# One kernel, eight cores: three norms in token halves, one of them begun inside the feed-forward

### What does this kernel compute?

```python
def _layernorm(x, axis=-1, eps=1e-05):
    m = jnp.mean(x, axis=axis, keepdims=True)
    v = jnp.var(x, axis=axis, keepdims=True)
    return (x - m) / jnp.sqrt(v + eps)

h = _L0_tok_ref(...)
h = h + _L0_attn_ref(_layernorm(h), ...)
h = h + _L0_ffn_ref(_layernorm(h), ...)     # norm 1, feed-forward: fp4 gate, up, silu, down
h = h + _L1_attn_ref(_layernorm(h), ...)    # norm 3, second attention; 16 heads of 64
h = h + _L1_ffn_ref(_layernorm(h), ...)     # norm 4, tower of 6 layers

def _L1_attn_ref(x, w_qkv, b_qkv, w_out, b_out, ln_gamma, ln_beta):
    xn = (x - mu) * jax.lax.rsqrt(var + EPS) * ln_gamma + ln_beta
    q, k, v = heads(jnp.split(xn @ w_qkv + b_qkv, 3, axis=-1))
    att = jax.nn.softmax(jnp.einsum('bhqd,bhkd->bhqk', q, k) * 64 ** -0.5, axis=-1)
    return out(jnp.einsum('bhqk,bhkd->bhqd', att, v)) @ w_out + b_out
```

### What does the change do?

Norms 1, 3 and 4 are made of a new class that goes by token halves: one operation covers both feature blocks of 128 tokens, and the two halves follow each other through the engines. Norm 3's first half is begun in the feed-forward while its second half is being rounded: the residual of the first half is added by an identity matmul into the down-projection's bank (`hold`) and copied by ScalarE, and its centring is done by TensorE too (`by_pe`). The second half of norm 3 runs inside the attention, beside projections of the first half; two head pairs are projected in halves, and the values of the first half come earlier. The lists of the second attention are put in another order on every engine. Feed-forward and attention share PSUM banks. The warming matmuls of norms 3 and 4 and two fills in the feed-forward go, the transposes of two weight blocks move behind those of x, and the tower starts when the first half of norm 4 is there.

```diff
...
+class HalfNorm:
+    def __init__(self, shared, src, dst, ready, mean_ps, stat_ps, gamma=None, beta=None, twice=False, by_pe=()):
...
+    def done(self, t):
+        return (self.scaled, self.first + t + 1) if self.gamma is None else (self.normed, self.first_affine + KD * (t + 1))
+    def of(self, x, t):
+        return x[:, :, 1 + t * P:1 + (t + 1) * P]
+    def spread_over(self, bank):
+        return bank.unsqueeze(1).broadcast_to([P, KD, P])
+    def centred_of(self, t):
+        return self.mean_ps[t][:, 0:KD * P].rearrange("p (k n) -> p k n", k=KD) if t in self.by_pe else self.of(self.dst, t)
+    def mean(self, pe, t):
+        for sem, value in self.ready(t):
+            pe.wait_ge(sem, value)
+        if t in self.by_pe:
+            for k in range(KD):
+                bank = self.mean_ps[t][:, k * P:(k + 1) * P]
+                pe.matmul(bank, self.c["ident"][:, :], self.of(self.src, t)[:, k, :], start=(k == 0), stop=False, skip_group_check=True)
+                for other in range(KD):
+                    mm = pe.matmul(bank, self.c["minus"][:, :], self.of(self.src, t)[:, other, :], start=False, stop=(other == KD - 1), skip_group_check=True)
+            mm.then_inc(self.centred, 1)
+        else:
+            for k in range(KD):
+                mm = pe.matmul(self.mean_ps[t][:, 0:P], self.c["ones"][:, :], self.of(self.src, t)[:, k, :], start=(k == 0), stop=(k == KD - 1))
+            mm.then_inc(self.mean_ready, 1)
+    def centre(self, dve, t):
+        dve.wait_ge(self.mean_ready, self.first_mean + t + 1 - len([x for x in self.by_pe if x < t]))
+        dve.tensor_tensor(self.of(self.dst, t), self.of(self.src, t), self.spread_over(self.mean_ps[t][:, 0:P]), ALU.subtract).then_inc(self.centred, 1)
+    def square(self, act, t):
+        act.wait_ge(self.centred, self.first + t + 1)
+        act.activation(self.sq[:, :, t * P:(t + 1) * P], self.centred_of(t), ACT.Square).then_inc(self.squared, 1)
+    def keep_centre(self, act, t):
+        act.wait_ge(self.centred, self.first + t + 1)
+        act.activation(self.of(self.dst, t), self.centred_of(t), ACT.Copy).then_inc(self.centre_kept, 1)
+    def variance(self, pe, t):
+        pe.wait_ge(self.squared, self.first + t + 1)
+        for k in range(KD):
+            mm = pe.matmul(self.stat_ps[t][:, 0:VAR_COLS], self.sq[:, k, t * P:(t + 1) * P], self.c["ones"][:, 0:VAR_COLS],
+                           start=(k == 0), stop=(k == KD - 1), skip_group_check=True)
+        mm.then_inc(self.var_ready, 1)
+    def keep_variance(self, dve, t):
+        dve.wait_ge(self.var_ready, self.first + t + 1)
...
+    def power(self, pool, t):
+        pool.wait_ge(self.var_kept, self.first + t + 1)
+        pool.tensor_tensor(self.rstd[:, t:t + 1], self.var[:, t:t + 1], self.c["expo"][:, 0:1], ALU.pow).then_inc(self.rstd_ready, 1)
+    def spread(self, pe, t):
+        pe.wait_ge(self.rstd_ready, self.first + t + 1)
+        pe.matmul(self.stat_ps[t][:, P:2 * P], self.rstd[:, t:t + 1].broadcast_to([P, P]), self.c["ident"][:, :], start=True, stop=True).then_inc(self.spread_ready, 1)
+    def scale(self, dve, t):
+        dve.wait_ge(self.spread_ready, self.first + t + 1)
+        if t in self.by_pe:
+            dve.wait_ge(self.centre_kept, 1)
+        dve.tensor_tensor(self.of(self.dst, t), self.of(self.dst, t), self.spread_over(self.stat_ps[t][:, P:2 * P]), ALU.mult).then_inc(self.scaled, 1)
+    def affine(self, act, t):
+        act.wait_ge(self.scaled, self.first + t + 1)
+        for k in range(KD):
+            x = self.of(self.dst, t)[:, k, :]
+            act.activation(x, x, ACT.Identity, bias=self.beta[:, k:k + 1], scale=self.gamma[:, k:k + 1]).then_inc(self.normed, 1)
...
-def wide_attention(nc, name, after, src, res, w_in, w_out, ident, mask, scale, bias_qk, bias_v, bias_out, loads):
+def wide_attention(nc, name, after, norm, src, res, w_in, w_out, ident, mask, scale, bias_qk, bias_v, bias_out, loads, loads_after, gu_ps, x_ps, h_ps):
...
-    proj_ps, score_ps, pt_ps = ph.psum("proj_ps", [P, 2, BANK]), ph.psum("score_ps", [P, 2, BANK]), ph.psum("pt_ps", [P, 2, BANK])
-    val_ps, acc_ps = ph.psum("val_ps", [P, BANK]), ph.psum("acc_ps", [P, KD, S])
+    proj_ps, score_ps, pt_ps = h_ps, gu_ps[:, 2:4, :], [x_ps[:, 0, :], gu_ps[:, 0, :]]
+    val_ps, acc_ps = x_ps[:, 1, :], gu_ps[:, 1, :].rearrange("p (m n) -> p m n", m=KD)
...
-    order = [0, 1, (0, 0), (1, 0), 2, 3, (0, 1), 4, (1, 1), 5, 6, 7]
+    order = [(0, 0), (0, 1), 0, 1, 2, 3, 4, (1, 0), 5, (1, 1), 6, 7]
     nth = {x: n for n, x in enumerate(order)}
-    homes = {0: proj_ps[:, 0, :], 1: proj_ps[:, 1, :], (0, 0): pt_ps[:, 0, :], (1, 0): pt_ps[:, 1, :]}
+    homes = {(0, 0): pt_ps[0], (0, 1): pt_ps[1], 0: proj_ps[:, 0, :], 1: proj_ps[:, 1, :]}
     homes.update({x: proj_ps[:, n % 2, :] for n, x in enumerate(order[4:])})
-    bank_free = {x: (n + 1 if n < 2 else n + 3) for n, x in enumerate(order[4:])}
+    bank_free = {x: n + 3 for n, x in enumerate(order[4:])}
 
...
+        def project_half(x, t):
+            for s in range(2):
+                for k in range(KD):
+                    mm = pe.matmul(homes[x][:, s * S + t * P:s * S + (t + 1) * P], w_in[:, k, s * INNER + x * P:s * INNER + (x + 1) * P],
+                                   tokens(src, k)[:, t * P:(t + 1) * P], start=(k == 0), stop=(k == KD - 1))
+            if t == QT - 1:
+                mm.then_inc(proj_full, 1)
+
+        def project_v(half, k):
+            at = 2 * INNER + half * BANK
+            mm = pe.matmul(homes[0, half], tokens(src, k)[:, 0:P], w_in[:, k, at:at + BANK], start=(k == 0), stop=(k == KD - 1))
+            if k == KD - 1:
+                mm.then_inc(proj_full, 1)
+
         begin(pe, after)
-        project(0); project(1); project(2); scores(0); project(3); project(4); scores(1); turn_probs(0, 0); project(5); project(6)
-        turn_probs(0, 1); turn_probs(1, 0); project(7); scores(2); values(0); project(8); project(9); turn_probs(1, 1)
-        turn_probs(2, 0); scores(3); turn_probs(2, 1); project(10); values(1); scores(4); turn_probs(3, 0); project(11); values(2)
-        scores(5); project_out(0); turn_probs(3, 1); turn_probs(4, 0); scores(6); values(3); project_out(1); turn_probs(4, 1)
-        turn_probs(5, 0); project_out(2); turn_probs(5, 1); values(4); scores(7); values(5); turn_probs(6, 0); turn_probs(6, 1)
-        project_out(3); project_out(4); turn_probs(7, 0); values(6); turn_probs(7, 1); project_out(5); values(7); project_out(6)
-        project_out(7)
+        pe.wait_ge(*norm.done(0))
+        project_half(0, 0)
+        norm.mean(pe, 1)
+        project_half(1, 0)
+        project_v(0, 0)
+        norm.variance(pe, 1)
+        project_v(0, 1)
+        norm.spread(pe, 1)
+        project_v(1, 0); project_v(1, 1)
+        pe.wait_ge(*norm.done(1))
+        project_half(0, 1); project_half(1, 1)
+        scores(0); project(4); scores(1); project(5); project(6); project(7); scores(2); turn_probs(0, 0); turn_probs(0, 1)
+        project(8); turn_probs(1, 0); project(9); scores(3); turn_probs(1, 1); values(0); scores(4); turn_probs(2, 0)
...
+        norm.affine(act, 0)
+        norm.square(act, 1)
+        norm.affine(act, 1)
...
+            for t in range(QT):
+                for m in range(KD):
+                    r = tokens(res, m)[:, t * P:(t + 1) * P]
+                    dve.scalar_tensor_tensor(r, acc_ps[:, m, t * P:(t + 1) * P], bias_out[:, m:m + 1], r, ALU.add, ALU.add).then_inc(added, 1)
...
+        norm.centre(dve, 1)
+        norm.keep_variance(dve, 1)
+        keep(0)
+        norm.scale(dve, 1)
+        keep(1)
...
+    def level_step(self, dve):
+        step = self.step_next
+        cols = self.chunk(self.dve_next)
+        if step == 0:
+            dve.wait_ge(self.magnitudes, self.dve_next + 1)
+        wait(dve, self.level_steps, Quantiser.ROUNDS * self.dve_next + step)
+        Quantiser.round(dve, step, self.scaled_raw[:, cols], self.level[:, 0:cols.stop - cols.start], self.above_of(self.dve_next)).then_inc(self.level_steps, 1)
+        self.step_next = (step + 1) % Quantiser.ROUNDS
+        self.dve_next += self.step_next == 0
+
...
-                                   start=(t == 0 and m == 0), stop=(t == QFT - 1), skip_group_check=True)
+                                   start=(n == 1 and t == 0 and m == 0), stop=(t == QFT - 1), skip_group_check=True)
...
+        def hold(n):
+            for m in range(KD):
+                pe.matmul(x_ps[:, n, m * P:(m + 1) * P], ident[:, :], tokens(src, m)[:, n * P:(n + 1) * P], start=(m == 0), stop=False, skip_group_check=True)
+
         begin(pe, after)
-        norm.mean(pe)
+        norm.mean(pe, 0)
+        norm.mean(pe, 1)
         turn_weights(0, 2)
-        norm.variance(pe)
+        norm.variance(pe, 0)
+        norm.variance(pe, 1)
         turn_weights(2, 4)
-        fill(gu_ps[:, 3, 0:S], 1)
-        norm.spread(pe)
-        turn_weights(4, n_gate)
+        norm.spread(pe, 0)
+        norm.spread(pe, 1)
```

(128 more changed lines are left out.)

106 lines of the change are left out of this document (51 added, 55 removed).

### What did one profiled run look like?

The page is one execution under the profiler, slowest core; times in us unless marked ns, Lnnn a source line. Parts: engine busy times, 40 slices in busy tenths (PEclk is TensorE's granted clock), DMA queues, the critical chain, the costliest instruction groups (busy, mean ns, idle before and its releaser), DMA issues.

```text
span 540.6 us, 11995 instructions; the slowest of 8 cores (536.6 to 540.6 us)
## 1 busy us (share of the span) xinstructions
PE 518.1 (96%) x4360; PEld 396.2 (73%) x4360; DVE 365.6 (68%) x1247; ACT 318.2 (59%) x965; POOL 175.1 (32%) x208
## 2 busy tenths in 40 slices
PE   9978788899998999999999999999999999999996
PEld 7766557666664579856996579866897579965896
DVE  4597688266736983589636984489735994389833
ACT  2188544155742696358852797448952788447952
POOL 1343310100005731258114741157123751066200
PEclk9997999999999999999999999999999999999999
DMA  7980000260002208040460408131370407123000
GB/s 205 340 267 2 1 1 1 78 235 2 1 0 111 85 21 309 14 167 21 141 201 1 168 22 280 62 144 44 110 233 2 167 21 260 73 86 102 21 1 21
DMA packets 15640, 54.34 MB, mean 101 GB/s; under 512 B 9681, under 2 KB 10706, under 8 KB 13022
## 3 DMA queue, kind: packets, MB, share of 16 engines
q1 hardware_dynamic: 15259, 52.97, 29.6%
q10 hardware_dynamic: 323, 0.61, 0.4%
HBM read 50.17 MB, written 0.26 MB: 93 GB/s over the span
## 4 chain that ended last, share of the span: by engine, by line
PE 83%; DVE 8%; DMA 4%; ACT 1%; issue 1%; POOL 1%; SPq 0%; DVEq 0%; POOLq 0%; ACTq 0%
PE lay_proj_ps L827 6%; PE lay_proj_ps L839 6%; PE lay_turn_ps L954 5%; PE lay_val_ps L900 5%; PE lay_score_ps L866 5%; PE lay_pt_ps L880 4%; PE lay_turn_ps L850 4%; PE lay_proj_ps L913 4%; PE lay_acc_ps L913 4%; PE lay_acc_ps L827 4%; PE lay_score_ps L827 3%; DMA tower_raw<-in_w_quant 3%; PE lay_proj_ps L954 3%; PE lay_acc_ps L962 3%; PE lay_proj_ps L962 3%; PE attn_proj_ps L586 2%
## 5 line engine op out<-in xcount | busy, mean ns | idle before, releaser
L1217 POOL TENSOR_TENSOR lay_rnorm<-lay_rnorm,expo 128x8 f32<-128x8 f32 x48 | 86.0, 1791 | 4.0
L1020 ACT ACTIVATE lay_probs<-lay_probs,lay_neg_max 128x128 f32<-128x128 f32 x192 | 74.7, 396 | 1.6 <-DVE lay_neg_max L1092 1.6
L1092 DVE CUSTOM_DVE_ANT_0 lay_probs<-lay_score_ps,local_mask,lay_rnorm 128x128 f32<-128x128 f32 x192 | 54.8, 346 | 5.3 <-PE lay_score_ps L866 5.3
L1221 POOL TENSOR_TENSOR lay_qk<-lay_qk,lay_rnorm 128x256 f32<-128x256 f32 x48 | 32.6, 679 | 54.4 <-DVE lay_qk L1138 53.2
L1116 DVE TENSOR_REDUCE lay_ssq<-lay_sq 128x8 f32<-128x512 f32 x48 | 32.6, 680 | 17.7 <-ACT lay_sq L1003 17.7
L1231 POOL TENSOR_TENSOR lay_rstd<-lay_var,expo 128x1 f32<-128x1 f32 x12 | 6.6, 551 | 103.4 <-DVE lay_var L1153 103.4
L1020 ACT ACTIVATION_READ_ACCUMULATOR lay_probs<-lay_probs,lay_neg_max 128x1 f32 x192 | 37.4, 195 | 0.0
L231 POOL TENSOR_TENSOR tower_norm_rstd<-tower_norm_var,expo 128x2 f32<-128x2 f32 x5 | 4.0, 795 | 97.1 <-DVE tower_norm_var L226 74.0
L850 PEld LDWEIGHTS lay_turn_ps<-start_consts,lay_qk 128*128 128x128 f32 x192 | 22.6, 141 | 16.8 <-issue 13.4
L1100 DVE TENSOR_TENSOR lay_probs<-lay_probs,lay_inv_sum 128x512 f32<-128x512 f32 x48 | 33.8, 704 | 1.6
L827 PE MATMUL lay_proj_ps<-att,xr 128*128 128x512 f32 x72 | 33.9, 593 | 0.0
(11 more groups left out here) (305 smaller groups left out, 1284.0 us busy)
## 6 DMA issues: line engine op xcount, KB each, us to landing
att<-in_w SPq DMA_DIRECT2D x5, 3072.0 KB, 13.0
w_ff<-in_w_ff SPq DMA_DIRECT2D x6, 2176.0 KB, 8.7
att<-in_w SPq DMA_DIRECT2D x5, 1024.0 KB, 6.1
tower_l<-in_l_w SPq DMA_DIRECT2D x1, 4096.0 KB, 29.3
att<-in_w SPq DMA_DIRECT2D x1, 4096.0 KB, 15.0
lay_v_shift<-lay_v_sb SPq DMA_DIRECT2D x24, 128.0 KB, 2.3
tower_raw<-in_w_quant SPq DMA_DIRECT2D x1, 2240.0 KB, 18.2
tower_spare<-in_l_w SPq DMA_DIRECT2D x1, 1792.0 KB, 9.8
```

Source lines behind the costliest of these rows:

```text
L1020: act.activation(probs[:, b % SLOTS, u, j, :], probs[:, b % SLOTS, u, j, :], ACT.Exp, bias=neg_max[:, b % SLOTS, u, j:j + 1], scale=-1.0, ...
L1092: dve.tensor_tensor_reduce(probs[:, b % SLOTS, u, j, :], score_ps[:, j, u * P:(u + 1) * P], mask[:, t, :], rnorm[:, g, t, head:head + 1], ...
L1217: pool.tensor_tensor(rnorm[:, g, t, :], rnorm[:, g, t, :], expo[:, :], ALU.pow).then_inc(rnorm_ready.sem, 1)
```

### How fast was the old version?

| what | value |
| --- | --- |
| median of 3 runs | 540.44 us (540.35 to 564.11) |
| the profiled execution, own time | 542.39 us |
| its span on the slowest core | 540.6 us (cores: 536.6 to 540.6) |
| busy in the span: TensorE, VectorE, ScalarE, GpSimd | 96%, 68%, 59%, 32% |
| granted TensorE clock, mean by core | 0.992 to 0.999 |

### What was expected?

TensorE was taken to limit both attentions, VectorE the feed-forward's end, with serial norm chains between. Gains of 4.3, 2.2 and 1 us make 7.5: 540.4 - 7.5 = 532.9, rounded to 533 us, range 529 to 538.5.

### Faster or slower?

The edit saved 1.0% of the run time.

| | before | changed |
| --- | --- | --- |
| median | 540.79 us | 535.56 us |
| lowest | 540.35 us | 534.04 us |
| span of the slowest core, profiled execution | 540.6 us | 534.1 us |
| spans of all cores in it | 536.6 to 540.6 | 529.0 to 534.1 |
| granted TensorE clock, mean by core | 0.992 to 0.999 | 0.986 to 0.997 |

The ratio is 0.9897, with a 95% interval of 0.9866 to 0.9927: about 5.5 us faster, within 2%.

The account below looks back on a forecast made before the run.

Parts of the forecast that it names:

- Norm 3: Ahead of the second attention: projections start when the last down-projection ends; 7.4 us less three costs and waits, 4.3 us gained.
- The end of the last down-projection: End of the feed-forward: extra work among its matmuls and the variance ahead of the last transposes end it 0.7 us later.
- Cut projections: Second attention: two projections cut in halves are sixteen matmuls of 0.26 us where eight took 3.73, costing 0.4 us more.
- the second half's statistics: Second attention: five small matmuls added to the busy TensorE, costing 1.3 us.
- the allowed waits: Overlap ahead of the second attention: 0.7 us allowed for waits, taking the gain from 5.0 to 4.3 us.
- Norm 4: Behind the second attention: operations half as long make the first half ready in 4.7 us instead of 6.9, 2.2 us gained.
- Norm 1: Ahead of the feed-forward: first half ready 2 us earlier, but weight transposes behind it and unchanged VectorE work leave 1 us.
- the falling clock: Without warming matmuls, a slow clock 3 us behind each of two norms, plus attention waits, takes back 7.5 us: 545 us; unlikely.
- The 6 us more of waiting: Second attention: part of the clock risk, in which the reordered attention waits 6 us more on VectorE.

### Why was the prediction right, and where it was wrong?

The forecast was 533 us, within 529 to 538.5, with 0.85 on within 2%. Measured: 535.56 us, 1.0% faster than before. The gain was forecast at 7.5 us and came out at 5.5. The time lies in the range partly by luck: norm 3 gave more than was forecast, norms 1 and 4 gave less, and the misses cancel in part.

**Main cause.** Norm 3, ahead of the second attention, no longer stops TensorE. From the feed-forward's first product to the attention's residual add the kernel took 80.9 us before and 75.0 after. With the norm put back whole between the two stages, still in halves and with all else of the change kept, it took 78.5: 3.4 us are the overlap, shown by that run (up to 0.2 of them may be three spare matmuls that it had there). The other 2.5 are mostly the halves that follow each other: 2.2 of them stand in the norm's own stretch. Norms 1 and 4 together moved nothing (1.1 us lost, 1.2 won on the median core), above all because in both the granted clock fell to 0.50, the 1.2 GHz level, on 10 of 16 cores.

**Norm 3, forecast 4.3 us, measured 5.9.** The mechanism was right. The end of the last down-projection was to be 0.7 us later and was 0.4 (19.9 instead of 19.6 us after the feed-forward's first product). Cut projections and the second half's statistics were to add 1.7 us to the attention, and waits 0.7 more; the attention grew by 1.2 in all (53.9 to 55.2). With the statistics outside it took 53.7, so they cost 1.5, forecast 1.3, and the cut projections and the allowed waits cost nothing that shows. A likely reason is that the new order has more projections to do before the first probabilities are asked for; no run separates it.

**Norm 4, forecast 2.2 us, measured 1.2 on the median core.** Right where the clock held: 9.0 to 7.0 us. Where it fell the stretch took up to 9.1 and the gain was zero, and the metric is the slowest core. With three spare matmuls in the norm it took 7.1 to 7.2 on every core.

**Norm 1, forecast 1.0 us kept, measured 1.1 lost.** The first half was ready 1.9 us sooner, as forecast. On cores that kept the clock the stretch was 20.1 us against 20.4, a gain of 0.2 to 0.3, so 0.7 to 0.8 of the forecast was missing even at the full clock. The first gate matmul came only 0.6 sooner; ahead of it stand the weight transposes, which alternate with ScalarE's copies and were moved behind x, and that they hold it is read from the order, not tested. Then 0.4 was lost again before the first product, which I have not traced to a cause. On cores that lost the clock the stretch was 21.5.

**The step that failed** is the sentence that the full clock after the norms of before makes a fall unlikely. The forecast had named the falling clock as its strongest risk and then argued from a profile in which spare matmuls kept the clock up. With these alone taken out of the kernel before, the clock fell to 0.50 around norm 3 on every core, and on the core shown the first projections took 6.08 us instead of 3.73. The risk was sized at 3 us behind each of two norms; it was 1.4 in norm 1 (21.5 against 20.1) and 2.1 in norm 4 (9.1 against 7.0). Behind norm 3, where TensorE no longer waits, the clock held. The 6 us more of waiting that the same sentence feared in the attention did not come.

In norm 1 it was not enough to put back the spare matmul that the change removed: with that one back the stretch still took 21.6 to 21.8 us, and the clock fell on all eight cores. With three, of which two stood among the weight transposes, it took 20.6 with the clock at 1.00 on all 16. Among the transposes, from 12 to 14 us after the first attention's first add, TensorE was busy for 1.42 us before and for 0.97 changed; with one spare matmul it was still 0.97, with three 1.36. I have not run the old order of the transposes, so which of the moves made that stretch thin is argued, not shown. The whole with three spare matmuls in each of the two norms, 534.1 us (ratio to before 0.9868, 0.9844 to 0.9891), is 1.5 us under the changed kernel, with intervals that overlap.

The same work met both clocks. In the second profile of the changed kernel two cores went through norm 1's stretch in the same step, with TensorE busy for 0.97 us of the thinnest 2 on both; in the 4 us behind, one was granted 1.00 and the other 0.57. The Trainium skill, page "TensorE: Matmul & The Clock Gate", section "What's actually happening", says that the array's clock is gated by how busy TensorE has lately been, between 1.2 and 2.4 GHz, and that the watching is free-running, not tied to the kernel. The traces agree, as those two cores show.

### What carries over to other kernels?

When a wait is removed by overlap, look at what stood in it: spare matmuls that seem to cost nothing may be holding the clock for the stage behind, and the profile that shows a full clock shows it with them. Read such a stretch on all cores, not on the slowest alone; if some cores keep the clock and others lose it, their difference is the price (here 2.1 us), measured without an experiment. Put spare matmuls where TensorE is thin: one in a stretch that was full already won nothing. A serial norm that can't be hidden is still shortened by halves that follow each other (7.4 to 5.2 us here). Hidden, it cost 1.5 us in the attention and 0.4 in the feed-forward.

### What did the runs show of the hardware?

- A fall of the clock is not decided by the work alone. In the two profiles of the changed kernel TensorE was busy for 0.97 us of the same 2 us on all 16 cores, with no idle gap over 0.7 us around them; 10 cores then fell to 0.50 and 6 kept 1.00. In the kernel before and in the one with three spare matmuls it was busy for 1.35 to 1.42 us of these 2, and none of 32 cores fell.
- The fall comes behind the thin stretch, when TensorE is busy again. On one core of the changed kernel the last gap among the transposes ended at 68.40 us; the spare matmul at 68.60 us took 1.15 us instead of 0.70, and the 4 us from 68.40 on were granted 0.57 with TensorE busy throughout.
- A clock of 0.81 can come to some cores of a die alone. With norm 3 put back whole, two cores of one die took 56.3 us for the attention, with 15 us of it at 0.81, and the two others 53.7 at 1.00.
- On a core that keeps its clock, a stage is exact to 0.1 us across chips: the six stretches of the kernel before were the same on 16 cores of two profiles.
